# First attention of a four-layer kernel: queries and keys of two heads projected together, scores over 64 partitions per head

### What does this kernel compute?

```python
q = (x @ Wq).reshape(B, N, H, Dh).transpose(0, 2, 1, 3)     # N=256, D=128, H=16, Dh=64
kv = x @ Wkv
k = kv[..., :H * Dh].reshape(B, N, H, Dh).transpose(0, 2, 1, 3)
v = kv[..., H * Dh:].reshape(B, N, H, Dh).transpose(0, 2, 1, 3)
s = jnp.einsum('bhid,bhjd->bhij', q * scale, k)
gm = jax.lax.stop_gradient(jnp.max(s, axis=-1, keepdims=True))
causal_mask = jnp.triu(jnp.ones((N, N), bool), 1)
p = jnp.where(causal_mask, 0.0, jnp.exp(s - gm))
num = jnp.einsum('bhij,bhjd->bhid', p, v)
out = num / (jnp.sum(p, axis=-1, keepdims=True) + EPS)
out = out.transpose(0, 2, 1, 3).reshape(B, N, H * Dh)
return out @ Wo + bo
```

### Which lines change?

Wq, Wk and Wv are rounded and split once at the start (six pieces of 512 columns). A step projects the queries of two heads with one `matmul3` and their keys with another: head h lies in partitions 64h to 64h+63. Scores are made over 64 partitions, the two heads in turn, each into its own bank; one signal follows the last of the twelve products. v is made by `matmul3` too, for one half of the tokens and four heads in each step, instead of all tokens and two heads.

```diff
...
 WEIGHTS = [
-    [("wqT0", (16, P), 64), ("wkT0", (16, P), 64), ("wv0", (1024,), P), ("wo0", (8, P), P), ("bo0", (P,), P)],
+    [("wq0", (1024,), P), ("wk0", (1024,), P), ("wv0", (1024,), P), ("wo0", (8, P), P), ("bo0", (P,), P)],
     [("e1w", (16, P), P), ("e2w", (16, P), P), ("e1b", (16,), P), ("rw", (15,), P), ("rb", (15,), P),
...
-        A = ctx.enter_context(nc.sbuf_tensor("a0_A", [P, 2 * PER, 2, P], F32R))
-        xA = ctx.enter_context(nc.sbuf_tensor("a0_xA", [P, 4, 2, T], F32R))
-        v = sb("v", [P, 4, NT, P])
+        W = ctx.enter_context(nc.sbuf_tensor("a0_W", [P, 3, 2, 1024], F32R))
+        qk = ctx.enter_context(nc.sbuf_tensor("a0_qk", [P, 2, 2, 2, T], F32R))
+        v = sb("v", [P, 4, NT, 2 * P])
         p = sb("p", [P, 4, 2, C])
...
         rec = sb("rec", [P, 2, 2, NT])
-        xA_ps = k.banks[0:2]
+        qk_ps = k.banks[0:2]
         s_ps, pT_ps = k.banks[2:4], k.banks[4:6]
...
+        def piece(i):
+            x, first = i % 3, i // 3 * 512
+            return w[("wq0", "wk0", "wv0")[x]][:, first:first + 512], x, slice(first, first + 512), 1.0 if x else 64 ** -0.5
         with nc.Block() as block:
...
                 std_of_rows(act, n, s["var"], s["std"])
-                for h in range(2 * PER):
-                    act.wait_ge(s["A_mm"], h + 1)
-                    act.activation(A[:, h, 0, :], k.banks[h % 4][:, 0:P], ACT.Identity, scale=64 ** -0.5
-                                   ).then_inc(s["A_rounded"], 1)
+                act.wait_ge(k.weights_in[phase], 16 * weight_pieces(phase))
+                for i in range(6):
+                    whole, x, part, scale = piece(i)
+                    act.activation(W[:, x, 0, part], whole, ACT.Identity, scale=scale).then_inc(s["W_rounded"], 1)
...
                             wait(act, s["ht_mm"], ni, item=True)
-                            modulated(act, k, phase, ni, xA_ps[0][:, T:2 * T], n.hT[:, ni.s // PER % 2, :], s["ht"])
+                            modulated(act, k, phase, ni, qk_ps[0][:, T:2 * T], n.hT[:, ni.s // PER % 2, :], s["ht"])
...
                     if nx.real:
-                        wait(act, s["s_mm"], nx.shift(-2), 2)
-                        for h in range(2):
-                            wait(act, s["xA_mm"], nx, 2, 1 - h)
-                            act.copy(xA[:, 2 * nx.ring(2) + h, 0, :], xA_ps[h][:, 0:T]).then_inc(s["xA_rounded"], 1)
-                        wait(act, s["o_mm"], nx.shift(-4))
-                        act.copy(v[:, nx.ring(4)], xA_ps[1][:, T:2 * T].rearrange("p (t d) -> p t d", t=NT)).then_inc(s["v"], 1)
+                        wait(act, s["s_mm"], nx.shift(-2))
+                        for i in range(2):
+                            wait(act, s["qk_mm"], nx, 2, 1 - i)
+                            act.copy(qk[:, nx.ring(2), i, 0, :], qk_ps[i][:, 0:T]).then_inc(s["qk_rounded"], 1)
+                        wait(act, s["o_mm"], nx.shift(-7 - nx.p % 2))
+                        act.copy(v[:, nx.s // 2 % 4, nx.p % 2, :], qk_ps[1][:, T:2 * T]).then_inc(s["v"], 1)
                     if at.real:
...
                 pe.wait_ge(k.weights_in[phase], 16 * weight_pieces(phase))
-                for h in range(2 * PER):
-                    if h >= 4:
-                        pe.wait_ge(s["A_cut"], h - 3)
-                    pe.matmul(k.banks[h % 4][:, 0:P], w["wqT0"][:, h, :], w["wkT0"][:, h, :], start=True, stop=True
-                              ).then_inc(s["A_mm"], 1)
-                pe.wait_ge(s["A_cut"], 2 * PER)
+                pe.wait_ge(s["W_cut"], 6)
...
                         wait(pe, s["xn"], ni, item=True)
-                        wait(pe, s["xA"], at, 2, 1)
-                        for t in range(NT):
-                            mm = pe.transpose(xA_ps[0][:, T + t * P:T + (t + 1) * P], n.xn[:, t, :], k.ident[:])
+                        wait(pe, s["qk"], at, 2, 1)
+                        for t in range(NT):
+                            mm = pe.transpose(qk_ps[0][:, T + t * P:T + (t + 1) * P], n.xn[:, t, :], k.ident[:])
                         mm.then_inc(s["ht_mm"], 1)
...
                     if at.real:
-                        for h in range(2):
-                            wait(pe, s["xA"], at, 2, 1 - h)
-                            wait(pe, s["exp"], at.shift(-1), 2, 1 - h)
-                            for t in range(NT):
-                                mm = matmul3(pe, s_ps[h][:, t * T:(t + 1) * T],
-                                             halves(xA, 2 * at.ring(2) + h, t * P, (t + 1) * P),
-                                             halves(n.hT2, at.s // PER % 2, 0, T), start=(t == 0))
-                            mm.then_inc(s["s_mm"], 1)
+                        wait(pe, s["qk"], at, 2)
+                        wait(pe, s["exp"], at.shift(-1), 2)
+                        for t in range(NT):
+                            for a, c in ((0, 0), (0, 1), (1, 0)):
+                                for h in range(2):
+                                    mm = pe.matmul(s_ps[h][:, t * T:(t + 1) * T],
+                                                   qk[64 * h:64 * h + 64, at.ring(2), 0, a, t * P:(t + 1) * P],
+                                                   qk[64 * h:64 * h + 64, at.ring(2), 1, c, :],
+                                                   start=(t == 0 and a == 0 and c == 0), stop=(a == 1),
+                                                   skip_group_check=True)
+                        mm.then_inc(s["s_mm"], 1)
                     if nx.real:
-                        c, item = nx.p * P, nx.s // PER % 2
+                        item = nx.s // PER % 2
                         if nx.p == 0:
...
                             wait(pe, s["ht"], at.shift(3), item=True)
-                        for h in range(2):
-                            wait(pe, s["xA"], nx.shift(-1), 2, 1 - h)
-                            for t in range(NT if h else 0):
-                                pe.matmul(xA_ps[1][:, T + t * P:T + (t + 1) * P], n.hT[:, item, t * P:(t + 1) * P],
-                                          w["wv0"][:, c:c + P], start=True, stop=True)
-                            matmul3(pe, xA_ps[h][:, 0:T], halves(A, 2 * nx.p + h, 0, P), halves(n.hT2, item, 0, T)
-                                    ).then_inc(s["xA_mm"], 1)
+                        t, first = nx.p % 2, nx.p // 2 * 2 * P
+                        for i in range(2):
+                            wait(pe, s["qk"], nx.shift(-1), 2, 1 - i)
+                            if i:
+                                matmul3(pe, qk_ps[1][:, T:2 * T], halves(n.hT2, item, t * P, (t + 1) * P),
+                                        [W[:, 2, part, first:first + 2 * P] for part in range(2)])
+                            matmul3(pe, qk_ps[i][:, 0:T], [W[:, i, part, nx.p * P:(nx.p + 1) * P] for part in range(2)],
+                                    halves(n.hT2, item, 0, T)).then_inc(s["qk_mm"], 1)
                     if at.real:
...
                         wait(pe, s["pT1"], b2)
-                        wait(pe, s["v"], b2)
+                        wait(pe, s["v"], b2.shift(1 - b2.p % 2))
                         wait(pe, s["oT"], b2.shift(-1))
-                        r = b2.ring(2)
+                        r, slot, c = b2.ring(2), b2.s // 2 % 4, b2.p % 2 * P
                         for j in range(NT):
...
                                 mm = pe.matmul(o_ps[64 * h:64 * h + 64, j * P:T],
-                                               v[:, b2.ring(4), j, 64 * h:64 * h + 64],
+                                               v[:, slot, j, c + 64 * h:c + 64 * h + 64],
                                                pT[:, r, h, 0:T] if j == 0 else pT[:, r, h, T:C],
...
                 dve.wait_ge(k.weights_in[phase], 16 * weight_pieces(phase))
-                for h in range(2 * PER):
-                    dve.wait_ge(s["A_rounded"], h + 1)
-                    dve.scalar_tensor_tensor(out=A[:, h, 1, :], in0=k.banks[h % 4][:, 0:P], scalar=64 ** -0.5,
-                                             in1=A[:, h, 0, :], op0=ALU.mult, op1=ALU.subtract).then_inc(s["A_cut"], 1)
+                for i in range(6):
+                    whole, x, part, scale = piece(i)
+                    dve.wait_ge(s["W_rounded"], i + 1)
+                    dve.scalar_tensor_tensor(out=W[:, x, 1, part], in0=whole, scalar=scale, in1=W[:, x, 0, part],
+                                             op0=ALU.mult, op1=ALU.subtract).then_inc(s["W_cut"], 1)
                 dve.wait_ge(k.gate_in[phase], 16 * GATE_PIECES)
...
                         for h in range(2):
-                            wait(dve, s["s_mm"], at, 2, 1 - h)
+                            wait(dve, s["s_mm"], at)
                             wait(dve, s["exp"], at.shift(-2), 2)
...
                     if nx.real:
-                        for h in range(2):
-                            if h == 0:
-                                wait(dve, s["xA_rounded"], nx, 2, 1)
```

(15 more changed lines are left out.)

### What does the profiler show before the change?

The page is one execution under the profiler, slowest core; times in us unless marked ns, Lnnn a source line. Parts: engine busy times, 40 slices in busy tenths (PEclk is TensorE's granted clock), DMA queues, the critical chain, the costliest instruction groups (busy, mean ns, idle before and its releaser), DMA issues. The chain is left out here.

```text
span 2884.6 us, 66559 instructions
## 1 busy us (share of the span) xinstructions
PE 2635.6 (91%) x21306; PEld 2275.2 (79%) x21368; DVE 1998.5 (69%) x6252; ACT 1464.2 (51%) x4193; POOL 589.8 (20%) x1099
## 2 busy tenths in 40 slices
PE   5999999998999989999999899977998786899898
PEld 5988888897888789999999799965666465666576
DVE  4888888886777467777777677765776324677687
ACT  3666666665555456666666323323455222455543
POOL 0000000000111000000000011126776014777422
PEclk9999999998999999999999999988999797999999
DMA  5000000002000244444444100008553652655100
GB/s 143 2 2 1 1 1 1 1 1 62 2 0 0 89 134 147 146 147 146 147 148 148 32 1 0 0 21 232 158 151 95 90 70 78 165 154 152 46 14 17
DMA packets 196042, 212.13 MB, mean 74 GB/s; under 512 B 12628, under 2 KB 179940, under 8 KB 194420
## 3 DMA queue, kind: packets, MB, share of 16 engines
q1 hardware_dynamic: 195828, 209.64, 26.9%
HBM read 108.95 MB, written 90.65 MB: 69 GB/s over the span
## 5 line engine op out<-in xcount | busy, mean ns | idle before, releaser
L138 POOL TENSOR_TENSOR hT<-hT 128x256 fp32r<-128x256 f32 x64 | 46.9, 733 | 1466.3 <-ACT hT L131 1466.3
L122 PE MATMUL bank<-hT,a_xA 128*128 128x256 f32 x768 | 227.3, 296 | 5.0 <-ACT a_p L459 2.8
L123 PE MATMUL bank<-hT,a_xA 128*128 128x256 f32 x768 | 216.6, 282 | 0.0
L124 PE MATMUL bank<-hT,a_xA 128*128 128x256 f32 x768 | 216.0, 281 | 0.0
L602 DVE TENSOR_REDUCE a_nmax<-bank 128x2 f32<-128x512 f32 x256 | 174.9, 690 | 56.0 <-PE bank L124 53.7
L1706 ACT ACTIVATE a_p<-bank 128x1024 f32<-128x1024 f32 (+1 forms) x256 | 193.5, 808 | 23.9 <-PE bank L1761 17.7
L1069 ACT ACTIVATE a_p<-a_p,a_nmax 128x256 f32<-128x256 f32 x256 | 128.1, 501 | 133.5 <-DVE a_nmax L1253 133.5
L480 ACT CAST a_xA<-bank 128x256 fp32r<-128x256 f32 x256 | 95.0, 373 | 197.3 <-PE bank L124 197.3
L1334 ACT ACTIVATE f_silu<-bank 128x512 f32<-128x512 f32 x128 | 76.5, 598 | 213.8 <-PE bank L124 213.8
L799 ACT ACTIVATE f_hidden<-bank,arena 128x256 f32<-128x256 f32 x256 | 120.5, 473 | 114.6 <-PE bank L124 113.4
L862 PE MATMUL bank<-arena,f_hidden 128*128 128x128 f32 x1024 | 172.0, 288 | 6.4 <-DVE f_acc L916 5.0
(11 more groups left out here) (304 smaller groups left out, 8346.6 us busy)
## 6 DMA issues: line engine op xcount, KB each, us to landing
pos_dram<-a_pos SPq DMA_DIRECT2D x128, 383.0 KB, 2.4
a_stack<-rows_dram SPq DMA_DIRECT2D x128, 320.0 KB, 4.1
rows_dram<-a_cut SPq DMA_DIRECT2D x192, 192.0 KB, 2.4
a_shifted<-pos_dram SPq DMA_DIRECT2D x128, 256.0 KB, 2.6
f_merged<-f_staged SPq DMA_DIRECT2D x16, 578.0 KB, 9.0
gate<-gates_dram SPq DMA_DIRECT2D x32, 256.0 KB, 11.1
arena<-in_task SPq DMA_DIRECT2D x4, 1156.0 KB, 8.5
x<-in_x SPq DMA_DIRECT2D x4, 512.0 KB, 8.6
```

The source lines that it names most:

```text
L122: pe.matmul(out, left[0], right[0], start=start, stop=False, skip_group_check=True)
L123: pe.matmul(out, left[0], right[1], start=False, stop=False, skip_group_check=True)
L124: return pe.matmul(out, left[1], right[0], start=False, stop=stop, skip_group_check=True)
```

### How fast was the old version?

| | |
|---|---|
| time, median of 3 runs | 2888.85 us (2888.77 to 2889.01) |
| profiled execution | 2886.5 us, span 2884.6 us |
| granted TensorE clock, mean | 0.966 |
| busy share of the span: PE, PEld, DVE, ACT, POOL | 91%, 79%, 69%, 51%, 20% |
| 290 to 331 us (41 us): PE, PEld, DVE, ACT busy | 40.55, 36.17, 33.94, 27.95 us |

### What was predicted before the run?

TensorE set the pace at 4.92 us a step; afterwards a chain through both maxima would bound it at 4.7. Gains of 28 us over 128 steps and 2 in set-up: 2889 - 30 = 2859, predicted 2860 us, range 2845 to 2926.

### What happened to the run time?

Run time went down by 0.66%.

| | before | changed |
|---|---|---|
| time, median | 2888.81 us (4 runs, 2888.38 to 2889.01) | 2870.57 us (4 runs, 2866.19 to 2871.63) |
| ratio, 95% interval | | 0.9934 [0.9917, 0.9951] |
| profiled execution, span | 2886.5, 2884.6 us | 2870.48, 2868.8 us |
| granted TensorE clock, mean | 0.966 | 0.964 |

The account below looks back on a forecast made before the run.

Parts of the forecast that it names:

- the two row groups: Score products: alternating row groups overlap, likelier than not, shrinking the block from 1.51 us to about 0.8 us.
- a chain through both maxima, masks, value and output products and transposes: Attention step: maxima wait for both heads' scores; new period about 3.85 us plus the score block, put at 4.7 us.
- 1.41 for the maxima and 0.3 of hand-overs: Attention step: time allowed for both maxima and for hand-overs, within the 3.85 us added to the score block.
- 2.13: Attention step: us from the second masks to the next scores, read from the kernel before and kept in the new period.
- The switch between array layouts: TensorE in each step: the reason for putting the period at 4.7 us instead of 4.65.
- The failed term of the sum: First attention: every step gains 0.22 us, 28 us over 128 steps.
- The term of 2 us gained in the set-up: Set-up: sixteen products with 12.3 us of idle time ahead go, six roundings of 512 columns come; perhaps 2 us gained.
- The v products: Projections in a step: v goes from four passes to three, about 0.08 us less.
- The other side: Score products: no row-group overlap, block 1.4 us, period 5.25 us, kernel about 2929 us; slower given chance 0.39.
- Its other half: Slower case, each step: besides the block staying at 1.4 us, the maxima wait for both heads.
- Half-way overlap: Score products: with a block of 1.1 us the kernel would end within a few us of before.

### Why was the prediction right, and where its sum was too large?

The main cause: with keys and queries of two heads in separate halves of the partitions, and their score products in turn, TensorE ran two products at a time. The starts of a pair lie less than 0.01 us apart. That shortened the block of twelve score products from 1.51 to 0.90 us and the plain step (one with no work but that of its two heads) from 4.91 to 4.68 us. With the products issued head after head and nothing else altered, the block was 1.25 us, the plain step 5.02 us, and the kernel took 2908.1 us: 37.5 us more than the changed kernel's 2870.6, and slower than the 2888.8 of before.

- That the two row groups (partitions 0 to 63 and 64 to 127) would overlap, likelier than not, was right. It was argued from the value product, which uses column groups. The block was put at 0.8 us and measured 0.90.
- That the step would then end on a chain through both maxima, masks, value and output products and transposes, with a period of 4.7 us, came out at 4.68 us, in part by luck, as its terms missed both ways. The block was 0.10 us longer. From its end to the second masks it took 1.46 us (297.34 to 298.80), where 1.41 for the maxima and 0.3 of hand-overs were allowed; the two maxima took 1.29. From the second masks to the next scores it took 2.31 us, not 2.13.
- The chain was half of the truth. A second chain, score products, projections, ScalarE's rounding, copy of v and exponentials, then the next score products into the same banks, is just as long. With the row maxima taken over half of the columns, which leaves out a part of the computation, the plain step stayed at 4.68 us; with the copy of v moved behind the exponentials it stayed at 4.68; with both it was 4.51.
- The switch between array layouts was given 0.05 us and costs more. From the transposes to the scores it is 0.75 us where it was 0.58, in every variant with row groups in which nothing else held the scores; 0.17 us of idle time ahead of the first weight load of the block goes with it. The way back costs too: 0.21 us instead of 0.12 from the start of the last score product to that of the first projection, and 0.22 instead of 0.12 from there to the second. The Trainium skill, page "TensorEngine Tiling (Array Packing)", section Tiling Modes, says that changing the tiling mode drains TensorE. The trace agrees with a cost of that kind, 0.17 us on the way in; no run took the switch away, so its cause is argued, not shown.
- The failed term of the sum is "0.22 us a step, 28 us over 128 steps". The size holds in half of the steps. In an item of eight steps, four gained 0.23 to 0.24 us each, and the other four 0.26 us together. Two of these four have the previous item's residual on VectorE, which delays the maxima, and TensorE waits: beyond the plain steps they take 0.66 us where they took 0.35. The other two prepare the next item, with two more transposes on TensorE and a modulation on ScalarE that holds the projections now that the block is short: 0.57 us beyond the plain steps, where it was 0.22. So an item gained 1.19 us, not 1.8. That is 19 us over 16 items, of which 4.5 were given back while the phase filled: the first maximum came 1.8 us later and the next three steps took 2.7 us more. 14.5 is near the 13.6 us by which the phase's last product moved. Maxima over half of the columns, which relieve VectorE, brought the changed kernel another 16.2 us, nearly all of it in the two steps with residual work and the one behind them; the kernel before gained 7.9 from the same.
- The term of 2 us gained in the set-up came out as a loss of 0.45 us. TensorE's 12.3 us of idle time ahead of the sixteen products was read as their cost, but the work behind them waited for a DMA of the gates (5.36 us of idle time on VectorE in the changed kernel, 2.29 in the one before), which the change does not touch.
- The v products, put at 0.08 us less, gained nothing that shows: the stretch from the first projection to the masks is 1.16 us in both kernels. What the shorter v gained went to the 0.10 us that the second projection starts later behind row groups.
- The other side, 2929 us without overlap at a block of 1.4 us, was not reached by any run. Head after head the block was 1.25 us and the kernel took 2908.1 us, but there the two heads still ran beside each other for a part of the block: the second began 0.34 us behind the first. Within a row group the starts are 0.118 us apart, as they are for products over 128 partitions, so twelve one by one would give a block of about 1.6 us by estimate, more than was forecast. Its other half, that waiting for both heads at once costs, was right: with a signal per head the same kernel took 2884.2 us.
- Half-way overlap with a block of 1.1 us was said to end within a few us of before. A straight line between the two orders measured (0.90 us and 2870.6, 1.25 us and 2908.1) puts it at about 2892 us, an estimate that agrees.

The range, 2845 to 2926 us, held 2870.6, and the likeliest time of 2860 was 10.6 us too low, mostly by the term over all 128 steps.

### What carries over to other kernels?

Count how many steps are like the one whose period was read before multiplying: steps in which another engine has extra work follow other chains, and a limit that was hidden in them comes out when the main engine gets faster. Here that took 0.65 us an item out of the 1.84 that eight steps at 0.23 would give, about half by VectorE's residual and half by the preparation of the next item. When the work of the busiest engine shrinks, follow each result around to the next use of its bank or buffer; two chains can be equally long, and then relieving either one alone changes nothing. Issue the products of heads packed into halves of the partitions in turn: head after head, with one signal for both, the same products made the kernel slower than before (2908.1 us), and with a signal for each head 0.2% faster (2884.2 us).

### What was not expected of the hardware?

Two row groups overlap with fp32r operands: twelve products of 256 columns took 0.90 us in turn and 1.25 us head after head. The weight loads did not prevent it. Their records have a median of 0.185 us for 64 x 128, against a mean of 0.19 us for 128 x 128, so the number of partitions does not shorten a load, as the Trainium skill has it (page "TensorE: Matmul & The Clock Gate", section LDWEIGHTS (loading the stationary operand): the columns count, not the contraction). Yet all twelve loads of a block lay within 0.77 us in turn, (0.77 - 0.19) / 11 = 0.053 us from start to start, and within 1.12 us head after head, 0.085 us from start to start, so loads of different row groups also run beside each other; the Trainium skill, page "TensorEngine Tiling (Array Packing)", section Tiling Modes, says the same, that different tiles can load weights and multiply in parallel.

Products issued head after head do not run so. The program has all six of one head first, but the other head's first product starts 0.34 us behind the first of the block, when three of the first head's six have still to start; with a signal for each head it is 0.35 us. Two products of one row group are never that close: within a row group the starts are about 0.118 us apart, the same as over 128 partitions, so fewer partitions do not make a product shorter, and it is the part run side by side that brings the block to 1.25 us, below the 1.51 of before. Why the second row group begins only then is not shown.
